# Biases of eleven linear layers written into PSUM by ScalarE instead of added by a matmul of ones, with a new weaving order

### What is the reference?

```python
# block 0 (two layers, "a"): three biased projections each
hl = h @ wl.T + b_l;  hs = h @ ws.T + b_s;  hr = h @ wr.T + b_r
ctx = (attn * upper) @ hl + diag(attn)[..., None] * hs + (attn * lower) @ hr
# block 1 (two layers, "b"): one biased projection each
h_lin = h @ W_lin[l].T + b_lin[l]
ctx = attention @ h_lin
# block 2 (attention, "c"): v and the output projection are biased
v = x @ Wv.T + bv;  out = softmax(q @ k.T * scale + bias) @ v;  return out @ Wo.T + bo
# block 3 (attention, "c"): q, k and v are biased; q and k get theirs elsewhere, on ScalarE
v = input_graph @ Wv + bv
```

### Which lines change?

ScalarE writes the bias, in f32 and times 64, from a broadcast copy in SBUF into the bank, and the first product adds onto it instead of opening the bank. Eleven biases are loaded, each spread over 128 partitions (192 KB). The 128x128 scores of block "a" move to columns 384 to 511 of bank a1, so that the bias of `hr` can be written while they are still read. Transposes and the q and k products open a bank by its first group of columns alone. The order strings, the first periods, the places of the weight splits and the filler matmuls at both ends are all new.

```diff
+BIASED = (0, 1, 2, 3, 4, 5, 8, 11, 12, 15, 16)
 ORDER = {            # all four strings new; "act" gets e, f, g for the bias writes
-    "act": "cnbxcbaccawccwcppcpbpwnbpbqammmbxmibiciawcinccbjnjjwccpbccpppbwj",
+    "act": "ppnwbgpbqgfammmbexmbiciieawcinccbejjwjcbcccppppnbwgfjcbxcbnacceeabcwcpewccp",
...
-        bias_hl = sb("bias_hl", [128, N_W + 1, D], f16)
+        bias_rows = sb("bias_rows", [128, len(BIASED), D])
...
+        u_a = a1[:, D:D + 128]
...
             def rows_first(bank, m, th):
-                ops = [(ones2[:, :], bias_hl[:, m, :])]
+                ops = []
                 for c in (0, 1):
                     ops += [(th[:, c, :], w_hi[:, m, c, :]), (th[:, c, :], w_lo[:, m, c, :])]
-                product(bank[:, 0:D], ops, last=False)
+                product(bank[:, 0:D], ops, first=False, last=False)
...
                     pe.wait_ge(*hta_lo_ready.at(g, k))
+                    pe.wait_ge(*bias_a_set.at(g, 3 * l + 1))
                     rows_first(a0, m, hta_hi)
...
+            def bias(bank, n, g, done):
+                if g == 0:
+                    i = 0 if n < 3 else 1 if n < 6 else 2
+                    act.wait_ge(bias_loaded[i], 16 * (3, 3, len(BIASED) - 6)[i])
+                    act.wait_ge(banks_opened, 1)
+                copy(bank[:, 0:D], bias_rows[:, n, :], scale=W_SCALE).then_inc(done[g], 1)
+
+            def biases_a(g):
+                for l in range(2):
+                    k = l + 1
+                    act.wait_ge(*hta_lo_ready.at(g, k))
+                    bias(a0, 3 * l, g, bias_a_set)
+                    yield
+                    act.wait_ge(*neg_max_ready.at(g, k))
+                    bias(a1, 3 * l + 1, g, bias_a_set)
+                    yield
+                    act.wait_ge(*hl_ready.at(g, k))
+                    bias(a0, 3 * l + 2, g, bias_a_set)
+                    yield
+
+            def biases_b(g):
+                for l in range(2):
+                    act.wait_ge(*mr_ready.at(g, l + 1))
+                    bias(b0, 6 + l, g, bias_b_set)
+                    yield
+
+            def biases_c(g):
+                if g:
+                    act.wait_ge(*pt_lo_ready.at(g - 1, quad(5, 1)))
+                bias(c1, 8, g, bias_c_set)
+                yield
+                act.wait_ge(*pt_lo_ready.at(g, quad(4, 2)))
+                bias(c2, 9, g, bias_c_set)
+                yield
+                act.wait_ge(*ot_lo_ready.at(g))
+                bias(c1, 10, g, bias_c_set)
+                yield
```

More of the change, by code:

```diff
@@ L15 @@
 W_STAGES = 4
+BIASED = (0, 1, 2, 3, 4, 5, 8, 11, 12, 15, 16)
 ORDER = {
-    "pe": "xyyybyaybyayywcwwwbwcacwcacccxxccxxxcxxyyabxxawbcwbyyyyyyyydbwcwxwxxcxxacxxwcccacccbxc",
-    "act": "cnbxcbaccawccwcppcpbpwnbpbqammmbxmibiciawcinccbjnjjwccpbccpppbwj",
-    "dve": "nbacaccaccncczcapapazppzbpabapabaapabapbipbbxabcibibbbacbmjbcccccajcaccabjqapapppbapababaa"
-           "cbbaxbcabpbabb",
-    "pool": "babqnacamb",
+    "pe": "wcxwawcccacccxxxcxxyyabxxawbwcbdyyyyyyyywbwcxxxxwcxxaxcwccaccccbxcxyyybyybayyyacbwwwxc",
+    "act": "ppnwbgpbqgfammmbexmbiciieawcinccbejjwjcbcccppppnbwgfjcbxcbnacceeabcwcpewccp",
+    "dve": "cacaccpczazpappazbpabapabaapabbapbbpixbacbibmibcbabjbacccccjccacbqaajappppbapbpbacbabaaxba"
+           "cbnbabbabcncca",
+    "pool": "qnacmabbab",
 }
 FIRST = {
[4 rows of a table removed]
[4 rows of a table added]
 }
 SPLITS = {
[L33 to L36, removed]
+    "act": [(0, 47), (0, 58), (1, 16), (1, 16), (1, 36), (1, 36), (1, 49), (1, 58),
+            (1, 59), (1, 64), (1, 67), (1, 71), (1, 71), (2, 3), (2, 11), (2, 11), (2, 23), (2, 36), (2, 36)],
+    "dve": [(0, -1), (1, 31), (1, 53), (1, 62), (1, 67), (1, 69), (1, 80), (1, 89),
+            (1, 97), (2, 3), (2, 3), (2, 12), (2, 15), (2, 36), (2, 36), (2, 45), (2, 52), (2, 52), (2, 67)],
 }
@@ L40 @@
 WARM_FIRST = {
-    (0, 41): 9, (0, 65): 5, (0, 79): 58, (1, 6): 14, (1, 25): 19, (1, 41): 15, (1, 59): 40, (2, 0): 11,
-    (2, 4): 5, (2, 41): 13, (2, 59): 22,
+    (0, 21): 9, (0, 28): 20, (0, 42): 5, (0, 58): 73, (0, 74): 9, (0, 78): 5, (1, 0): 17, (1, 9): 10,
+    (1, 21): 15, (1, 25): 17, (1, 31): 25, (1, 66): 10, (1, 70): 15, (1, 74): 9, (1, 78): 18, (2, 21): 13,
+    (2, 31): 19,
 }
 WARM_LAST = {
[5 rows of a table removed]
[5 rows of a table added]
 }
@@ L139, in gnn_stack_kernel @@
             for n in ("shift", "total", "neg_mean", "squares"))
-        spent = {of: sb(f"spent_{of}", [128, D]) for of in ("in", "ab", "bc", "c")}
+        spent = {of: sb(f"spent_{of}", [128, D]) for of in ("in", "ab", "bc")}
+        spent["c"] = node_c[1]
         psum = lambda name: ctx.enter_context(nc.psum_tensor(name, [128, 512], f32))
@@ L174, in gnn_stack_kernel @@
         hta_hi_ready, hta_lo_ready = Signal("hta_hi_ready", 2), Signal("hta_lo_ready", 2)
+        bias_a_set, bias_b_set, bias_c_set = Signal("bias_a_set", 6), Signal("bias_b_set", 2), Signal("bias_c_set", 3)
         ua_done, row_max_ready, neg_max_ready = Signal("ua_done", 2), Signal("row_max_ready", 2), Signal("neg_max_ready", 2)
@@ L223, in gnn_stack_kernel @@
         w_hi_split, w_lo_split = sem("w_hi_split"), sem("w_lo_split")
-        b_loaded, b_hi_split, b_lo_split, b_spread = sem("b_loaded"), sem("b_hi_split"), sem("b_lo_split"), sem("b_spread")
-        bias_zeroed = sem("bias_zeroed")
+        bias_loaded = [sem(f"bias_loaded{i}") for i in range(3)]
         norms0_loaded, norms_loaded, beta_loaded = sem("norms0_loaded"), sem("norms_loaded"), sem("beta_loaded")
-        qk_bias_loaded = sem("qk_bias_loaded")
+        qk_bias_loaded, banks_opened = sem("qk_bias_loaded"), sem("banks_opened")
         consts_set, consts_ready, dve_consts = sem("consts_set"), sem("consts_ready"), sem("dve_consts")
@@ L233, in quad @@
             return (layer - 4) * QUADS + j + 1
-        b_rows = self_part[0:N_W + 1, :]
-        b_hi, b_lo = (of[0:N_W + 1, 0, :, :].rearrange("p c n -> p (c n)") for of in (pt_hi, pt_lo))
         def woven(engine, splits=None, idle=None, **streams):
@@ L284, in load_norms, with load_biases @@
                         .then_inc(norms0_loaded if i < 2 else norms_loaded, 16)
+            def load_biases(i, first, last):
+                for n in range(first, last):
+                    m = BIASED[n]
+                    sp.dma_start(bias_rows[:, n, :], biases[m:m + 1, :].to_broadcast([128, D])).then_inc(bias_loaded[i], 16)
             load(0)
-            for m in range(W_STAGES):
+            for m in range(W_STAGES - 1):
                 load_weight(m)
+            load_biases(0, 0, 3)
+            load_weight(W_STAGES - 1)
             load(1)
             load_norms(0, 2)
[L291 to L295, removed]
             load_weight(4)
+            load_biases(1, 3, 6)
             load_norms(2, 4)
@@ L302, in _ @@
             sp.dma_start(beta_col[:, :], beta[0:1, :].to_broadcast([128, 1])).then_inc(beta_loaded, 16)
-            for m in range(8, N_W):
+            load_weight(8)
+            load_biases(2, 6, len(BIASED))
+            for m in range(9, N_W):
                 load_weight(m)
@@ L322, in product @@
                 for i, (a, b) in enumerate(pairs_of):
-                    mm = nc.tensor.matmul(out_ap, a, b, start=first and i == 0, stop=last and i == len(pairs_of) - 1)
+                    mm = nc.tensor.matmul(out_ap, a, b, start=first and i == 0, stop=last and i == len(pairs_of) - 1,
+                                          skip_group_check=True)
                 return mm
             def rows_first(bank, m, th):
-                ops = [(ones2[:, :], bias_hl[:, m, :])]
+                ops = []
                 for c in (0, 1):
                     ops += [(th[:, c, :], w_hi[:, m, c, :]), (th[:, c, :], w_lo[:, m, c, :])]
-                product(bank[:, 0:D], ops, last=False)
+                product(bank[:, 0:D], ops, first=False, last=False)
             def rows_rest(bank, m, th, tl, lo_ready):
@@ L346, in columns @@
                             (w_lo[:, m, c, cols], th[:, c, :])]
-                return product(bank[:, cols], ops)
+                return product(bank[:, cols], ops, first=o == 0)
             def columns_high(bank, m, th, o):
@@ L366, in turned @@
                 for c in range(CHUNKS):
-                    mm = nc.tensor.transpose(bank[:, c * 128:(c + 1) * 128], src(c), ident[:, :])
+                    mm = nc.tensor.matmul(bank[:, c * 128:(c + 1) * 128], src(c), ident[:, :], start=c == 0, stop=True,
+                                          is_transpose=True, skip_group_check=True)
                 return mm
@@ L373, in weights @@
                     pe.wait_ge(w_lo_split, W_INDEX[layer] + last + 1)
-                    pe.wait_ge(b_spread, 32)
-                    pe.wait_ge(dve_consts, 4)
             def chain_a(g):
@@ L389, in chain_a @@
                         pe.wait_ge(*ctx_a_ready.at(g - 1, 2))
-                    product(a1[:, 0:128], [(hta_hi[:, c, :], hta_hi[:, c, :]) for c in range(CHUNKS)], last=False)
```

(25 more changed lines are left out.)

### What does the profiler show before the change?

The page is one execution under the profiler, slowest core; times in us unless marked ns, Lnnn a source line. Parts: engine busy times, 40 slices in busy tenths (PEclk is TensorE's granted clock), DMA queues, the critical chain, the costliest instruction groups (busy, mean ns, idle before and its releaser), DMA issues.

```text
span 3048.0 us, 89342 instructions
## 1 busy us (share of the span) xinstructions
PE 3023.4 (99%) x35765; PEld 2384.0 (78%) x35765; DVE 2634.0 (86%) x7641; ACT 2070.9 (68%) x6037; POOL 410.9 (13%) x652
## 2 busy tenths in 40 slices
PE   8999999999999999999999999999999999999998
PEld 6777777777777777777777777777777777777777
DVE  6888888888888888888888888888888888888885
ACT  5676676766766666766766767667667667667665
POOL 1111111111111111111111111111111111111110
PEclk9999999999999999999999999999999999999999
DMA  5000000000000000000000000000000000000000
GB/s 180 11 11 10 14 11 11 12 14 11 11 14 10 12 14 10 11 13 11 12 10 14 11 11 11 14 11 11 14 10 11 14 11 11 12 13 11 11 7 7
DMA packets 37911, 47.94 MB, mean 16 GB/s; under 512 B 4542, under 2 KB 37498, under 8 KB 37498
## 3 DMA queue, kind: packets, MB, share of 16 engines
q1 hardware_dynamic: 37468, 42.19, 4.3%
q10 hardware_dynamic: 30, 0.03, 0.0%
HBM read 29.59 MB, written 12.58 MB: 14 GB/s over the span
## 4 chain that ended last, share of the span: by engine, by line
PE 95%; issue 1%; DVE 1%; ACT 0%; POOL 0%; POOLq 0%; ACTq 0%
PE bank_a L323 28%; PE bank_c L323 23%; PE bank_b L323 19%; PE bank_c L367 8%; PE bank_b L354 4%; PE bank_c L500 4%; PE bank_b L361 2%; PE bank_c L515 1%; PE bank_b L367 1%; PE bank_a L367 1%; PE bank_c L516 1%; PE bank_c L517 1%; PE bank_b L451 1%; PE bank_a L399 1%; PE bank_b L431 0%
## 5 line engine op out<-in xcount | busy, mean ns | idle before, releaser
L692 ACT ACTIVATE prob<-score,neg_head_max 128x128 f32<-128x128 f32 x1536 | 494.8, 390 | 13.3 <-DVE neg_head_max L943 8.4
L323 PE MATMUL bank_c<-htc_hi,w_lo 128*128 128x128 f16 x2304 | 405.4, 219 | 0.0
L323 PE MATMUL bank_c<-htc_lo,w_hi 128*128 128x128 f16 x2304 | 405.4, 219 | 0.0
L323 PE MATMUL bank_c<-htc_hi,w_hi 128*128 128x128 f16 x2304 | 405.4, 219 | 0.0
L323 PE MATMUL bank_a<-w_hi,hta_hi 128*128 128x384 f16 x1152 | 377.3, 328 | 0.0
L323 PE MATMUL bank_a<-w_lo,hta_hi 128*128 128x384 f16 x1152 | 375.9, 327 | 0.0
L938 DVE SCALAR_TENSOR_TENSOR score<-bank_c,bias 128x384 f32<-128x384 f32 x512 | 282.0, 551 | 66.8 <-PE bank_c L500 66.7
L741 DVE SCALAR_TENSOR_TENSOR pt_lo<-bank_c,pt_hi 128x384 f16<-128x384 f32 x512 | 274.0, 549 | 34.6 <-ACT pt_hi L572 27.4
L1032 POOL TENSOR_TENSOR rstd_a<-var_eps_a,minus_half 128x1 f32<-128x1 f32 x128 | 109.1, 853 | 1359.0 <-DVE var_eps_a L755 1359.0
L943 DVE TENSOR_REDUCE neg_head_max<-score 128x3 f32<-128x384 f32 x512 | 281.9, 551 | 6.9
L572 ACT ACTIVATE pt_hi<-bank_c 128x384 f16<-128x384 f32 x512 | 231.1, 477 | 60.6 <-PE bank_c L367 60.6
(11 more groups left out here) (204 smaller groups left out, 9421.7 us busy)
## 6 DMA issues: line engine op xcount, KB each, us to landing
x_in<-x SPq DMA_DIRECT2D x64, 192.0 KB, 2.4
out<-y_out SPq DMA_DIRECT2D x64, 192.0 KB, 1.8
w_stage<-w_t SPq DMA_DIRECT2D x10, 576.0 KB, 5.0
adj_in<-adj SPq DMA_DIRECT2D x64, 64.0 KB, 2.1
score<-w_t SPq DMA_DIRECT2D x5, 576.0 KB, 5.8
prob<-w_t SPq DMA_DIRECT2D x4, 576.0 KB, 6.6
norms<-norm_rows SPq DMA_DIRECT2D x8, 192.0 KB, 6.2
qk_bias<-biases SPq DMA_DIRECT2D x6, 0.5 KB, 3.6
```

Of the source, the lines that this page charges most:

```text
L323: mm = nc.tensor.matmul(out_ap, a, b, start=first and i == 0, stop=last and i == len(pairs_of) - 1)
L692: ex = nc.scalar.activation(prob[:, j, c, :], score[:, j, c, :], ACT.Exp, bias=neg_head_max[:, j, c:c + 1])
```

### How fast was the old version?

| | |
|---|---|
| median of the timed runs | 3049.47 us |
| profiled execution, its own time | 3049.77 us |
| its span, first to last instruction | 3048.0 us |
| TensorE matmul busy | 3023.4 us (99%), 35765 instructions |
| VectorE busy | 2634.0 us (86%) |
| ScalarE busy | 2070.9 us (68%) |
| GpSimd busy | 410.9 us (13%) |
| granted TensorE clock, mean | 0.999 |
| chain of work that ended last | TensorE 95%, issue 1%, VectorE 1% |

### Did it help?

Faster: a run takes 2.3% less time than it did.

The changed kernel takes 2978.66 us (median of 4 runs, 2978.58 to 2979.32), the kernel before 3049.02 us beside it: the ratio is 0.977, with a 95% interval of 0.9753 to 0.9787. That is 70 us less, against 109 us forecast, and outside the range given (2928 to 2972 us). The profiled execution has a span of 2976.7 us (3048.0 before).

A forecast was written before the change was run, and what follows sets the result against it. The prediction took TensorE to bound the kernel almost everywhere: 3049.5 us, less 114 for the removed products of ones, plus 5 for waits and extra bias loads, gives 2940 us, expected between 2928 and 2972.

The forecast's parts named there:

- What bounds the kernel, and what the products are worth on TensorE: TensorE bounds almost everywhere; 704 products of ones with a bias each hold its queue about 0.162 us, 114 us in all.
- All of it on the path that sets the end: On TensorE, all 114 us of removed products, 1.8 us of each graph, would come off the kernel's time.
- The 5 us for waits and for the extra loads at the start: Added to the time: 5 us for some new waits on TensorE and the extra loads of biases at the start.
- the busy shares of VectorE (91%) and ScalarE (84%): In the 500 us stretch, shrunk to 481 us, VectorE keeps 439 us and ScalarE rises to about 402, both below TensorE.
- Nothing else on TensorE changes in cost: Apart from the 704 removed products, TensorE's work costs the same; what the change adds falls on ScalarE, 341 us.
- The way to a slower kernel, with all writes exposed in the chains (3276 us): All 704 bias writes exposed at 0.484 us: TensorE waits 341 us to save 114; slower by over 0.2% had chance 0.04.

### Why was the prediction right and wrong?

**What bounds the kernel, and what the products are worth on TensorE: right.** The forecast was that TensorE bounds the kernel and that each of the 704 products of ones holds its queue for 0.162 us, 114 us in all. In the traces the distance from an f16 product of 384 columns to the next one is 0.1625 us. That these products left TensorE is the main cause of the measured 70 us: in the new order, with nothing written by ScalarE, taking them out moved the time from 3071.0 to 2969.65 us, 101 us. The new order took back 22 us of it and TensorE's waits for ScalarE's writes 9 us.

**"All of it on the path that sets the end": this step failed.** The forecast let all 114 us come off the time. TensorE's queue is on the path, but so are chains that leave it, run through VectorE and ScalarE and come back to it after a time that did not depend on TensorE's work in between. Where such a chain has no slack, work that leaves TensorE between its two ends turns into waiting. In the old order, with the products taken out and nothing put in their place, the kernel took 2978.3 us, where the full 114 us would have given 2935: the transposes of the attentions of blocks a and b waited 0.29 and 0.33 us longer in every graph, about two products each. The way from the transposes of `node_a` to that of `attn_b` was 4.29 us with the two products in it and without them. The transpose of `attn_a` started 0.14 us after ScalarE's copy `sides` in both kernels; `attn_a` itself was ready long before, and the copy stood behind another block's steps in ScalarE's fixed order. With 159 us of VectorE's work elsewhere in the period taken away, both ways stayed as they were; the 9.8 us that this saved came at another wait, which the kernel before had as well. Moving the steps of other blocks off these ways was not tried. In the new order one such chain takes back one product (0.163 us of each graph, 10 us): from the q and k products to the transposes of `prob` it is 3.26 us either way. The busy shares before did not show it, but the trace did: the weight load in front of the transpose of `attn_b` had waited for `attn_b` in 43 of the 43 graphs between 500 and 2500 us. A chain that is already waited for has no slack to give.

**The 5 us for waits and for the extra loads at the start: mis-sized, about 44 us, and for the wrong reason.** The forecast judged slack by the busy shares of VectorE (91%) and ScalarE (84%), both below TensorE. These shares came out near (89% and 81%), and in the changed kernel neither load could be seen in the time. With ScalarE's 704 copies kept but written elsewhere and waited for by nobody, the kernel took 2970.5 us, as without any copies (2969.65 us); with 166 us of VectorE's work taken from the changed kernel it took 2977.8 us, against 2978.7. What the 44 us are, step by step (the first step takes in all that is new beside the products and the writes: order strings, start, loads of the biases, places in the banks):

| | median us | step us |
|---|---|---|
| before | 3049.3 | |
| new order and start, products of ones kept | 3071.0 | +21.7 |
| products taken out, biases left out | 2969.65 | -101.3 |
| biases written by ScalarE and waited for (the changed kernel) | 2978.66 | +9.0 |

So the new order is the largest part with 21.7 us, 13.1 us are the part of the 114 that taking the products out did not bring (114.4 - 101.3; 10 of them are the chain to `prob`, the rest lies at the ends), and 9.0 us are the writes: 43.8 in all. The kernel before, timed beside the changed one, took 3049.02 us, 0.3 less than in the table.

**"Nothing else on TensorE changes in cost": this step failed too.** The new order strings were taken as neutral. With the same eleven products in it, a graph takes 0.232 us longer in the new order, 15 us over 64 graphs, and the two ends of the kernel 5 to 7 us more. The traces show where the 0.232 us lie: one of the two groups of q and k products in a graph starts 0.10 us after ScalarE's copy `qk` has ended (at least 0.21 us before), which costs 0.19 us, and the transposes of `node_b` behind it start 0.06 us after VectorE's `node_b` has, which costs 0.13; the rest gives 0.09 back. No run took these two places away. That does not make the new order the worse choice for this kernel: it costs 22 us where the products are kept, but with the products out and no writes it is 9 us faster than the old order (2969.65 against 2978.3 us), since only one product of a graph falls into a chain without slack and not four (0.162 us of each graph against 0.676). The old order with the writes in it was not tried.

**The way to a slower kernel, with all writes exposed in the chains (3276 us): the mechanism is there, at one place.** One write of eleven, into bank a0, holds TensorE, by 0.126 us in a graph. The writes cost 9 us in all, not 341.

**The ends: only bounded.** What the span has beyond 64 periods is 85.6 us before and 95.3 after. In the old order without the products of ones it is 84.2 us, in the new order with them 90.9 and without them 94.9. So about 5 us come with the new order and start, and 4 more once the products have left it. Between 12 and 52 us of the span the granted clock averages 0.87 after and 0.96 before, that is, more of the start ran at the lower of the two levels (1.2 GHz), and the DMA share is 0.92 against 0.80, with eleven loads of 192 KB more. No run separated the loads from the new start of the order.

The Trainium skill, page "Perfetto Trace Analysis", section "Identifying the Most-Contended Engine", warns that the busy share of matmuls is not a good measure of how close a kernel is to its roofline, because matmuls are pipelined. Here too that share says little: the page of the profile gives TensorE 99% busy before and after, while 0.52 us of each graph is new waiting.

### What carries over to other kernels?

Work taken from the busiest engine shortens the kernel only where the chains that leave this engine and return to it have slack; in kernels with a fixed order of instructions, look for the instruction of the engine that is already waited for in every period, measure the way from where its chain left the engine, and count what you remove on that way as not saved. Look also at what stands on that way: here part of it was work of other blocks, put there by the fixed orders of ScalarE and VectorE. Busy shares of the other engines (89% and 81% here) did not tell any of that, and neither did the engine's own. A change that comes with a new order is two changes: time the new order with the old work in it once (3071.0 us here, against 3049.3 in the old one).

### What did the runs show of the hardware?

A copy of 128x384 f32 on ScalarE from SBUF took 488 to 500 ns into a PSUM bank and 521 ns back into SBUF (704 copies each, the second in a kernel that writes every bias row onto its source). The Trainium skill, page "ScalarE: Activation LUTs", section "Step-by-step: what each stage is for", says that ScalarE writes faster to PSUM than to SBUF; the rows agree: the copies into PSUM are 4 to 6% shorter.

The matmul that adds onto a bias written by ScalarE started 0.15 us after the write's row ended (1521.23 to 1521.38 us), so it is about 0.64 us from the write's start to the first product, against 0.162 us of queue for the product of ones that it replaces. It pays where all but a little of that is hidden: of the one write that TensorE waits for, 0.126 us shows.
